# Three fronts of a state-space and expert kernel: new placement numbers for the late work, 32-row products for spreads and exponents, one bias product for the logits

## The chip, the cores and the metric

The kernel runs on all eight cores of one Trainium2 chip. The 64 images are split evenly: each core computes eight of them, and the cores exchange nothing. The metric is the device time of the slowest core, in microseconds (us), as a median of runs.

## The reference

Only the shape of the computation matters here. `x` is 64 images of 64 channels on 32 x 32 pixels.

```python
x = x + _L0_conv_ref(_gn(x), ...)          # diagonal recurrence over 63 steps
t = _to_tokens(x)                          # 1024 tokens of 64 channels per image
t = t + _L1_attn_ref(_ln_t(t), ...)        # two state-space passes, forward and backward
t = t + _L1_ffn_ref(_ln_t(t), ...)         # eight experts, the best two per token
x = _from_tokens(t, x)

def _mamba3(x, in_proj, conv_w, conv_b, A_log, dt_bias, D, norm_w, out_proj):
    z, xbc, dt = jnp.split(x @ in_proj, [D_INNER, D_INNER + CONV_DIM], axis=-1)
    xbc = silu(causal convolution of xbc, 4 taps)
    xh, Bm, Cm = jnp.split(xbc, [D_INNER, D_INNER + D_STATE], axis=-1)
    dt = softplus(dt + dt_bias)
    y = _ssd(xh, dt, -jnp.exp(A_log), Bm, Cm) + xh * D     # chunked scan
    yg = y * silu(z)
    return (yg * rsqrt(mean(yg * yg) + EPS) * norm_w) @ out_proj

def _L1_ffn_ref(x, router_w, router_b, expert_w, expert_b):
    router_probs = softmax(x @ router_w + router_b)
    top_p, top_i = top_k(router_probs, 2); top_p = top_p / sum(top_p)
    expert_out = einsum('bnd,edc->bnec', x, expert_w) + expert_b
    return sum over the chosen two of top_p * expert_out
```

## The kernel before, in words

A core holds its eight images as four pairs (`NB` = 4); the two images of a pair (`b`) and the two directions of the scan (`e`) make four streams `q = 2 * e + b`. After the diagonal recurrence, each pair goes through a **front** (projections, convolution, step sizes, exponents, transposes), then through **chunks** (eight chunks of 128 tokens of the scan), then through **late work**: root mean square, output projection, residual, second layer norm, routing, selection of two experts, expert products. `pairs` interleaves them: front of pair 0, chunks 0, front 1, chunks 1, front 2, chunks 2, front 3, chunks 3, and then the late work of pair 3 alone (`late`). In fronts 1 to 3 the late work of the pair before is issued between the steps of the front. Every engine has its own program with semaphores between them (`await_`), and runs it strictly in order.

The order inside a front is set by a table, `SCHED`. A front of TensorE (PE) walks through 40 **fills** numbered `j`: each computes one 128 x 512 piece into one of four PSUM banks (`j % FB`), and another engine reads it out before fill `j + 4` may write there. The fills are, in order, 4 `bc` and 8 `x` (convolution, two or four fp32 products each), 8 `z`, 8 `e` (exponents: a 0/-1 selection `sele` times the running sums `U`, in bf16), 4 `bt` and 8 `xt` (each four 128 x 128 transposes). ScalarE (ACT) reads fills 0 to 31 out (SiLU, Exp, Copy), VectorE (DVE) reads `xt` and multiplies it by the step sizes (line L1415). After fill `j`, an engine does the steps whose number in `SCHED` is `j`:

```python
for j in range(STEPS):
    if j < NF:
        fill(t, j)
    for f in OWN.get(j, ()):
        f(t, before)
    if before is not None:
        for f in LATE.get(j, ()):
            f(before, t)
```

The late steps that the prediction speaks of, in the order of their dependence, with lines of the profile: squares and means (ACT L1061, PE L602), roots (ACT L1067, L1070), output projection (PE L602 with `sb_wout`), scaling and sum (DVE L1428, L1433), `turn_sum` (PE transposes L631), residual (DVE L1442), layer norm (DVE L1321 to L1346, with ACT L986 and a power on GpSimd, POOL L1707), `turn_experts` (PE transposes L525), copies (ACT L1075), `route` (PE L648 bias, L649 logits), `select` (21 small DVE operations, L1466 to L1486), `turn_shares` (PE L658), copies (ACT L1084), and the **expert loop**. The loop has eight steps (`ex0` to `ex8`): two **spreads** (PE L667, each takes a share of an expert to 128 rows by 512 tokens, in PSUM bank 4 or 5), two DVE products of tokens and shares (L1499), and a sum (PE L683). A spread must wait until DVE has read its bank:

```python
u, g, b = UNITS[i]
if i >= 2:
    await_(pe, scaled, t, i - 1)
mm(ps[:, 4 + i % 2, :], share_of[:, b, g, :], SHARES_T[:, HALF * u:HALF * u + HALF],
   start=True, stop=True).then_inc(spread_mm.sem, 1)
```

The step sizes of the pair's own front are a second thread, mostly on DVE: two scans (L1368), splitting into bf16 parts (L1374 to L1379), rows for GpSimd (L1382, then POOL L1699), decays to the chunk's end (L1387, then ACT L1049), and `dt_rows` (L1401), whose result `Z` PE transposes into banks 4 and 5 (`turn_dt`, L525) and ACT copies to `ZT`. The chunks begin on PE with masks (L838) and decays (L845), when the last `xt` product and all of `ZT` are there. In `late`, the spreads (L788) have four banks, and the sums are L809.

## Time and profile before

| what | us |
|---|---|
| median of three runs | 648.74 (647.05 to 649.37) |
| time of the profiled execution | 650.2 |
| its span, slowest core (core 3) | 648.4 |
| spans of the eight cores | 644.4 to 648.4 |
| PE busy in the span | 523.9 (81%) |
| DVE, ACT, POOL busy | 434.0, 332.3, 251.8 |

The time of the profiled execution is 1.8 us more than its span, and 1.5 us above the median of the runs. In the profile, "PE" is a product on TensorE and "PEld" the load of its weights; L numbers are lines of the kernel. An fp32 product shows as two or four records, so a count behind "x" is often a multiple of the number of instructions. The clock that TensorE was granted stands as a share of 2.4 GHz. In the span, front 1 runs from 243.1 to 315.6, front 2 from 364.8 to 437.7, front 3 from 486.1 to 559.6, and the late work of the last pair from 601.8 to the end.

### The profile page before, as it was taken

What the parts mean: (1) busy time and instruction counts of PE and PEld (TensorE: products, weight loads), DVE (VectorE), ACT (ScalarE), POOL (GpSimd) and SP (SyncE); (2) the same over time, 40 slices, a digit from 0 to 9 for tenths busy, and PEclk for the clock granted to TensorE, in tenths of its full rate; (3) what the DMA queues carried; (4) which work ended last, traced back from release to release, by engine and by line L of the source; (5) the groups of instructions that cost most, each with busy time, mean ns of one, the idle gap of its engine ahead of it and who ended that gap; (6) DMA issues with size and microseconds to landing.
All of it is one profiled execution on the core that took longest, in us unless ns stands there. A gap on an engine that the chain in (4) does not pass through costs nothing.

```text
span 648.4 us, 19002 instructions; the slowest of 8 cores (644.4 to 648.4 us)
## 1 busy us (share of the span) xinstructions
PE 523.9 (81%) x8040; PEld 323.3 (50%) x8040; DVE 434.0 (67%) x894; ACT 332.3 (51%) x738; POOL 251.8 (39%) x349
## 2 busy tenths in 40 slices
PE   0059999728987879979898998998879979898477
PEld 0057776612356662445476533636762435486251
DVE  0647778635527975867778565876965868686774
ACT  0065555446474578582345885604578572257310
POOL 0114565300626860332377207107750332397000
PEclk9999999857876989989888898796889889899879
DMA  8300001110500100620110023201000620100021
...
DMA packets 10574, 24.35 MB, mean 38 GB/s; under 512 B 2524, under 2 KB 5752, under 8 KB 9464
## 3 DMA queue, kind: packets, MB, share of 16 engines
...
q10 hardware_dynamic: 1536, 1.55, 1.0%
...
## 4 chain that ended last, share of the span: by engine, by line
PE 55%; DVE 22%; ACT 12%; issue 5%; POOL 2%; ACTq 2%; DMA 1%; DVEq 0%; POOLq 0%
PE ps L476 9%; PE ps L580 8%; PE ps L858 5%; PE ps L873 5%; PE ps L602 4%; PE ps L683 3%; DVE sb_work L1620 3%; PE ps L575 3%; PE ps L525 3%; PE ps L882 2%; PE ps L667 2%; PE ps L591 2%; DVE sb_work L1327 2%; DVE sb_work L1415 2%; PE ps L557 1%
## 5 line engine op out<-in xcount | busy, mean ns | idle before, releaser
L1199 ACT ACTIVATE sb_work<-ps 128x512 f32<-128x512 f32 x128 | 71.4, 600 | 61.5 <-PE ps L845 61.4
L476 PE MATMUL ps<-sb_work 64*64 64x128 f32 (+31 forms) x2536 | 81.9, 266 | 4.6 <-issue 2.4
L1620 DVE TENSOR_TENSOR sb_work<-sb_work,ps 128x512 f32<-128x512 f32 x96 | 61.3, 682 | 34.4 <-ACT sb_work L1204 21.9
L1699 POOL TENSOR_TENSOR sb_work<-sb_work,sb_hdelta 128x512 bf16<-128x512 f32 x32 | 37.3, 1201 | 111.6 <-DVE sb_work L1382 111.6
L476 PEld LDWEIGHTS ps<-sb_work 64*64 64x64 f32 x2536 | 66.5, 140 | 14.9 <-DVE sb_work L1303 10.3
L1734 POOL TENSOR_TENSOR sb_work<-sb_work 128x256 f32<-128x256 f32 x64 | 48.5, 778 | 45.9 <-DVE sb_work L1415 45.9
L580 PE MATMUL ps<-sb_work,sb_wc 128*128 128x512 f32 x128 | 64.8, 662 | 0.0
L858 PE MATMUL ps<-sb_work 32*128 32x128 f32 x256 | 52.6, 332 | 6.7 <-DVE sb_work L1620 6.3
L1742 POOL TENSOR_TENSOR sb_work<-sb_work 128x512 f32<-128x512 f32 x32 | 40.8, 1276 | 39.8 <-ACT sb_work L1199 39.8
L1759 POOL TENSOR_TENSOR sb_work<-sb_work 128x256 f32<-128x256 f32 x64 | 46.7, 750 | 13.7 <-DVE sb_work L1638 13.6
L873 PE MATMUL ps<-sb_work 128*32 128x128 f32 x1024 | 43.4, 322 | 10.4 <-DVE sb_work L1638 8.9
L1681 POOL TENSOR_TENSOR sb_work<-sb_work 128x128 f32<-128x128 f32 (+30 forms) x62 | 24.6, 397 | 62.9 <-ACT sb_work L981 36.9
L858 PEld LDWEIGHTS ps<-sb_work 32*128 32x128 f32 x256 | 39.6, 216 | 18.7 <-PE ps L858 8.1
L580 PEld LDWEIGHTS ps<-sb_work,sb_wc 128*128 128x128 f32 x128 | 25.8, 208 | 35.7 <-issue 35.0
L1028 ACT ACTIVATE sb_work<-ps,sb_cols 128x512 f32<-128x512 f32 x48 | 31.5, 684 | 22.8 <-PE ps L580 21.4
L1309 DVE TENSOR_TENSOR ps<-ps,sb_work 64x128 f32<-64x128 f32 (+30 forms) x124 | 33.4, 269 | 13.9 <-ACT sb_work L981 9.5
L873 PEld LDWEIGHTS ps<-sb_work 128*32 128x32 f32 x1024 | 32.4, 128 | 18.9 <-DVE sb_work L1638 10.9
L1713 POOL TENSOR_TENSOR sb_work<-sb_work 128x1024 f32<-128x1024 f32 x8 | 18.7, 2357 | 54.5 <-DVE sb_work L1411 54.5
L1499 DVE TENSOR_TENSOR sb_work<-sb_work,ps 128x512 f32<-128x512 f32 x48 | 30.8, 684 | 11.2 <-PE ps L667 11.2
L525 PE MATMUL ps<-sb_ident,sb_work 128*128 128x128 f32 x120 | 24.8, 357 | 14.1 <-DVE sb_work L1346 10.4
L975 ACT ACTIVATE ps<-ps 128x128 f32<-128x128 f32 (+31 forms) x63 | 14.9, 236 | 40.4 <-PE ps L476 40.4
L1638 DVE SCALAR_TENSOR_TENSOR sb_work<-sb_work,sb_cols,ps 128x256 f32<-128x256 f32 x64 | 28.4, 477 | 9.9 <-PE ps L882 9.8
...
## 6 DMA issues: line engine op xcount, KB each, us to landing
...
```

Source lines behind the costliest of these rows:

```text
L476: ins = mm(to(h), w[rows, m], rhs[rows], start=start, stop=stop, skip_group_check=True, tile_position=(C * h, C * (h ^ GATE_AT[g][2])))
L525: t = nc.tensor.transpose(dst[:, Q * (k % KH):Q * (k % KH + 1)], src[:, Q * k:Q * k + Q], ident[:])
L580: ins = mm(o, wc[:, e, jj, 0:DI], xs[:, a:a + HALF], start=jj == 0, stop=jj == 1)
L858: ins = mm(ps[:, 4, Q * q:Q * q + Q], BCS[p0:p0 + 32, b, Q * c:Q * c + Q], C4[p0:p0 + 32, q, Q * c:Q * c + Q], start=True, stop=True, tile ...
L873: ins = mm(ps[hs, bank, ys], XDT[:, q, c, hs], LMS[k % 2][:, q, h, :], start=q % 2 == 0, stop=k == 0, skip_group_check=True, tile_position ...
L1199: do(LMS[k % 2][:, q, :, :], ps[:, q, :].rearrange("p (h t) -> p h t", h=HEADS), ACT.Exp, bias=0.0).then_inc(exp_done.sem, 1)
L1309: tt(ig[mine], gate(GATE_I, n, h, N), GG[par][other, 0:N], ALU.mult).then_inc(ig_done, 1)
L1620: tt(LM[:, q, :, :], LM[:, q, :, :], ps[:, 4, Q * q:Q * q + Q].unsqueeze(1).to_broadcast([P, HEADS, Q]), ALU.mult).then_inc(m_done.sem, 1)
L1699: tt(V[:, k, :, :], W2[:, Q * k:Q * k + Q].unsqueeze(1).to_broadcast([P, HEADS, Q]), hdelta[:].unsqueeze(2).to_broadcast([P, HEADS, Q]), A ...
L1734: tt(hv(XDEC[:, k % 2, 2 * e:2 * e + 2, :]), hv(XDT[:, 2 * e:2 * e + 2, c, :]), ZT[:, c, 2 * e:2 * e + 2, HEADS:2 * HEADS].unsqueeze(3).to ...
L1742: tt(LM, LM, GS[k % 2].unsqueeze(1).to_broadcast([P, HEADS, Q]), ALU.mult).then_inc(mp_done.sem, 1)
L1759: tt(SZ[:, qs, cs], SZ[:, qs, cs], XC[:, qs, cs], ALU.mult).then_inc(yg_done.sem, 1)
```

## The change

Four things change.

First, the table `SCHED` has new numbers for almost all late and own steps of the fronts (the `c_` and `e_` rows, for the chunks, keep theirs), and on GpSimd the root of the second norm now comes ahead of the eight products of `decay_rows` instead of behind them.

Second, `turn_dt` with its semaphore is gone from PE and `copy_dt` from ACT. The transposes of `Z` are now two more fills, `("zt", 0, u, 0)`, between `bt` and `xt`, in the four banks of the fills; there are 42 fills. The `e` fills are now ordered by half `u` first.

Third, `e` fills and spreads use 32 rows of weights instead of 128: the other rows of `sele` and `share_of` are zero, so the product is the same. Streams `q` = 0 to 3 lie in four different groups of 32 rows, the spreads of images `b` = 0 and 1 in two.

Fourth, the logits' bias goes to all tokens in one product of 128 columns (64 in `late`) instead of in one of 16 columns for each 128 tokens.

```diff
-    pe_square1=1, pe_square0=2, pe_project1=2, pe_project0=4, pe_turn_sum=9, pe_turn_experts=20, pe_route=21, pe_turn_dt=26,
+    pe_square1=1, pe_square0=2, pe_project1=3, pe_project0=3, pe_turn_sum=5, pe_turn_experts=17, pe_route=20,
...
+        fills += [("e", b, u, e) for u in range(NU) for e in range(2) for b in range(2)]
         fills += [("bt", b, u, 0) for b, u in both]
+        fills += [("zt", 0, u, 0) for u in range(NU)]
...
                 elif what == "e":
                     await_(pe, u_done, t, 1)
-                    ins = mm(o, sele[:, 2 * e + b, :], U[:, us], start=True, stop=True)
+                    rows = stream(2 * e + b)
+                    ins = mm(o, sele[rows, 2 * e + b, :], U[rows, us], start=True, stop=True, skip_group_check=True,
+                             tile_position=(rows.start, 0))
                 else:
-                    src = BCS[:, b, us] if what == "bt" else XC[:, 2 * e + b, us]
+                    if what == "zt":
+                        await_(pe, z_step, t, 2)
+                    src = {"bt": BCS[:, b, us], "zt": Z[:, us], "xt": XC[:, 2 * e + b, us]}[what]
...
+            def bias_of(bank, n):
+
+                mm(ps[:, bank, 0:2 * NE * n].rearrange("p (k e) -> p k e", k=n), ones_bf[:, 0:Q],
+                   biasrow[:].unsqueeze(1).to_broadcast([P, n, 2 * NE]), start=True, stop=False, skip_group_check=True)
...
+            def spread_of(bank, u, g, b):
+
+                rows = slice(32 * b, 32 * b + 32)
+                mm(ps[:, bank, :], share_of[rows, b, g, :], SHARES_T[rows, HALF * u:HALF * u + HALF], start=True, stop=True,
+                   skip_group_check=True, tile_position=(rows.start, 0)).then_inc(spread_mm.sem, 1)
...
             def front(t, before, _):
+
+                if before is not None:
+                    norm_root(before)
                 decay_rows(t, before)
-                if before is not None and SCHED["pool_root"] >= NCH:
-                    norm_root(before)
```

Where the table moves instructions, the engine's own order shows it. **PE in the first half of a front**, from the third `bc` fill on (L575, now L577); L602 are means and output projections, L580 (now L582) `x` fills, L583 (now L585) `z` fills. Before:

```order
L575 MATMUL ps<-sb_work,sb_wc 64x512 x4
L602 MATMUL ps<-sb_work,sb_ones_di 64x512 x4
L602 MATMUL ps<-sb_work,sb_wout 64x512 x4
L575 MATMUL ps<-sb_work,sb_wc 64x512 x4
L580 MATMUL ps<-sb_work,sb_wc 128x512 x2
L602 MATMUL ps<-sb_work,sb_wout 64x512 x4
L580 MATMUL ps<-sb_work,sb_wc 128x512 x10
L631 MATMUL ps<-sb_ident,sb_work 128x128 x8
L580 MATMUL ps<-sb_work,sb_wc 128x512 x4
```

and now:

```order
L577 MATMUL ps<-sb_work,sb_wc 64x512 x4
L602 MATMUL ps<-sb_work,sb_ones_di 64x512 x4
L577 MATMUL ps<-sb_work,sb_wc 64x512 x4
L602 MATMUL ps<-sb_work,sb_wout 64x512 x8
L582 MATMUL ps<-sb_work,sb_wc 128x512 x4
L631 MATMUL ps<-sb_ident,sb_work 128x128 x8
L582 MATMUL ps<-sb_work,sb_wc 128x512 x12
L585 MATMUL ps<-sb_work,sb_wz 128x512 x6
L527 MATMUL ps<-sb_ident,sb_work 128x128 x8
L585 MATMUL ps<-sb_work,sb_wz 128x512 x2
```

`turn_sum` (L631) stood behind the sixth `x` fill (L580, x2 and x10: two products a fill), after both projections; it now stands behind the second, and `turn_experts` (now L527) ahead of the last two `z` fills.

**PE around the expert loop**: L591 (now L597) are `bt`, `zt` and `xt` transposes, L658 (now L663) `turn_shares`, L667 (now L671) spreads, L683 (now L693) sums. Before:

```order
L591 MATMUL ps<-sb_ident,sb_work 128x128 x32
L658 MATMUL ps<-sb_ident_bf,sb_shares 32x128 x32
L667 MATMUL ps<-sb_work,sb_share_of 128x512 x2
L673 MATMUL ps<-sb_work,sb_bpart 128x512 x3
L676 MATMUL ps<-sb_ident,sb_work 128x128 x4
L667 MATMUL ps<-sb_work,sb_share_of 128x512 x2
L683 MATMUL ps<-sb_work,sb_expert 64x512 x2
L667 MATMUL ps<-sb_work,sb_share_of 128x512 x2
L683 MATMUL ps<-sb_work,sb_expert 64x512 x2
```

and now:

```order
L597 MATMUL ps<-sb_ident,sb_work 128x128 x16
L663 MATMUL ps<-sb_ident_bf,sb_shares 32x128 x32
L597 MATMUL ps<-sb_ident,sb_work 128x128 x8
L671 MATMUL ps<-sb_work,sb_share_of 128x512 x2
L683 MATMUL ps<-sb_work,sb_bpart 128x512 x3
L686 MATMUL ps<-sb_ident,sb_work 128x128 x4
L671 MATMUL ps<-sb_work,sb_share_of 128x512 x2
L693 MATMUL ps<-sb_work,sb_expert 64x512 x2
L597 MATMUL ps<-sb_ident,sb_work 128x128 x4
L671 MATMUL ps<-sb_work,sb_share_of 128x512 x2
L693 MATMUL ps<-sb_work,sb_expert 64x512 x2
L597 MATMUL ps<-sb_ident,sb_work 128x128 x4
```

Four of the eight `xt` fills stood ahead of the shares and four behind the last step but one; now the two `zt` fills stand ahead of the loop, four `xt` fills between its steps and four at its end.

**DVE around `select`**, which begins with L1466 (now L1456): L1346 (now L1336) is the norm's scaling, L1382 (now L1372) the rows for GpSimd, L1387 and L1389 the decays and `Z`, L1401 (now L1391) `dt_rows`. Before:

```order
L1331 TENSOR_REDUCE sb_work<-sb_work 128x16
L1346 SCALAR_TENSOR_TENSOR sb_work<-sb_work 128x1024
L1387 TENSOR_TENSOR sb_work<-sb_work 64x1024 x2
L1389 TENSOR_SCALAR sb_work<-sb_work,sb_cols 128x1024
L1401 SCALAR_TENSOR_TENSOR sb_work<-sb_work,sb_cols 128x1024
L1466 TENSOR_REDUCE sb_work<-ps 128x16
L1467 TENSOR_TENSOR sb_work<-ps,sb_work 128x128
L1468 SCALAR_TENSOR_TENSOR sb_work<-sb_work,sb_rank 128x128
```

and now:

```order
L1369 SCALAR_TENSOR_TENSOR sb_work<-sb_work,sb_cols 128x1024
L1336 SCALAR_TENSOR_TENSOR sb_work<-sb_work 128x1024
L1372 TENSOR_SCALAR sb_work<-sb_work,sb_cols 128x1024
L1377 TENSOR_TENSOR sb_work<-sb_work 64x1024 x2
L1379 TENSOR_SCALAR sb_work<-sb_work,sb_cols 128x1024
L1456 TENSOR_REDUCE sb_work<-ps 128x16
L1457 TENSOR_TENSOR sb_work<-ps,sb_work 128x128
L1458 SCALAR_TENSOR_TENSOR sb_work<-sb_work,sb_rank 128x128
```

and at the end of `select`, where L1489 is the product of tokens and shares and L1405 that of `xt`:

```order
L1478 TENSOR_TENSOR sb_work<-sb_work,sb_shares 128x128
L1476 CAST sb_shares<-sb_work 128x16x8
L1391 SCALAR_TENSOR_TENSOR sb_work<-sb_work,sb_cols 128x1024
L1489 TENSOR_TENSOR sb_work<-sb_work,ps 128x512 x4
L1400 COPY sb_work<-sb_work 128x16
L1401 COPY sb_work<-sb_work 128x16
L1405 TENSOR_TENSOR sb_work<-ps,sb_work 128x512
L1489 TENSOR_TENSOR sb_work<-sb_work,ps 128x512 x2
L1405 TENSOR_TENSOR sb_work<-ps,sb_work 128x512
```

`dt_rows` stood ahead of `select` and now stands behind it, and the splitting (L1364 to L1369) now comes between the norm's variance and its scaling.

## Rows read from the trace of the kernel before

**Rows 1.** Busy time of each engine in four stages: front 0, front 1, front 2, front 3

```profile
core 3: us, PE busy (x) PEld busy (x) DVE busy (x) ACT busy (x) POOL busy (x), PEclk, DMA share, GB/s
148.70:196.60 47.90, 43.19 (x164) 19.83 (x164) 24.34 (x26) 26.50 (x42) 14.96 (x10) 0.83 0.20 44
...
243.10:315.60 72.50, 67.40 (x338) 30.22 (x334) 51.03 (x80) 40.48 (x63) 18.33 (x14) 0.94 0.20 44
...
364.80:437.70 72.90, 68.69 (x338) 31.16 (x334) 51.04 (x80) 41.11 (x64) 18.36 (x14) 0.91 0.20 44
...
486.10:559.60 73.50, 67.17 (x338) 29.52 (x334) 51.96 (x80) 40.31 (x63) 18.34 (x14) 0.94 0.20 44
```

**Rows 2.** The same view, front 2 from 409.0 to 415.6

```profile
409.00:415.60 6.60, 6.55 (x26) 4.47 (x27) 5.10 (x15) 5.94 (x13) 0.00 (x0) 0.50 0.57 136
```

**Rows 3.** PE in order of time, front 2: start, length, instructions, idle time before

```profile
383.23 9.63 PE L580 MATMUL ps<-sb_work,sb_wc 128*128 128x512 f32 x20
392.69 1.23 PE L631 MATMUL ps<-sb_ident,sb_work 128*128 128x128 f32 x8
...
405.32 1.09 PE L525 MATMUL ps<-sb_ident,sb_work 128*128 128x128 f32 x8 [0.69 <-DVE sb_work L1346]
...
411.93 1.91 PE L525 MATMUL ps<-sb_ident,sb_work 128*128 128x128 f32 x8
...
418.41 0.63 PE L658 MATMUL ps<-sb_ident_bf,sb_shares 128*32 128x128 bf16 x32
420.01 0.61 PE L667 MATMUL ps<-sb_work,sb_share_of 128*128 128x512 bf16 x2 [0.97 <-ACT sb_work L1084]
...
434.50 1.97 PE L591 MATMUL ps<-sb_ident,sb_work 128*128 128x128 f32 x16
...
437.74 0.28 PE L838 MATMUL ps<-sb_mask,sb_ident_bf 32*32 32x128 bf16 x16 [0.26 <-DVE sb_work L1415]
437.95 0.39 PE L845 MATMUL ps<-sb_work 32*128 32x512 bf16 x4
```

**Rows 4.** One step of the expert loop in front 2, PE and then DVE

```profile
423.52 0.61 PE L667 MATMUL ps<-sb_work,sb_share_of 128*128 128x512 bf16 x2
424.07 1.08 PE L683 MATMUL ps<-sb_work,sb_expert 128*64 128x512 f32 x4
...
424.02 1.28 DVE L1499 TENSOR_TENSOR sb_work<-sb_work,ps 128x512 f32<-128x512 f32 x2 [0.33 <-PE ps L667]
```

**Rows 5.** DVE in order of time, front 2

```profile
379.11 4.59 DVE L1368 TENSOR_TENSOR_SCAN sb_work<-sb_reset,sb_work 64x1024 f32<-64x1024 f32 x2
...
384.94 1.28 DVE L1433 TENSOR_TENSOR sb_work<-sb_work 128x512 f32<-128x512 f32 x2
...
390.24 0.81 DVE L1382 TENSOR_SCALAR sb_work<-sb_work,sb_cols 128x1024 f32<-128x1024 f32 x1
393.49 1.29 DVE L1442 TENSOR_TENSOR sb_work<-sb_work,ps 128x512 f32<-128x512 f32 x2 [2.44 <-PE ps L631]
...
404.04 1.23 DVE L1346 SCALAR_TENSOR_TENSOR sb_work<-sb_work 128x1024 f32<-128x1024 f32 x1 [3.40 <-POOL sb_work L1707]
...
410.06 1.28 DVE L1401 SCALAR_TENSOR_TENSOR sb_work<-sb_work,sb_cols 128x1024 f32<-128x1024 f32 x1 [1.62 <-ACT sb_work L1049]
411.26 0.28 DVE L1466 TENSOR_REDUCE sb_work<-ps 128x16 f32<-128x128 f32 x1
```

**Rows 6.** ACT in order of time, front 2

```profile
377.60 1.28 ACT L1067 ACT_TABLE_LOAD   x1
...
391.38 1.23 ACT L1042 ACTIVATE sb_work<-sb_work,sb_ucol 128x1024 bf16<-128x1024 f32 x1
```

**Rows 7.** PE in order of time, expert loop of the last pair

```profile
630.52 1.91 PE L809 MATMUL ps<-sb_work,sb_expert 128*64 128x512 f32 x4 [0.91 <-DVE sb_work L1601]
...
639.97 0.61 PE L788 MATMUL ps<-sb_work,sb_share_of 128*128 128x512 bf16 x2
640.50 1.08 PE L809 MATMUL ps<-sb_work,sb_expert 128*64 128x512 f32 x4
```

**Rows 8.** Groups of instructions by line, front 2: busy us, mean ns, idle before

```profile
L648 PEld LDWEIGHTS ps<-sb_biasrow,sb_ones_bf 128*128 128x128 bf16 x8 | 1.5, 184 | 0.9 <-ACT sb_work L1075 0.9
```

More of the change, by code:

```diff
@@ L592, in fill @@
                 ins.then_inc(fill_mm.sem, 1)
-            def turn_dt(t):
-                await_(pe, z_step, t, 2)
-                for k in range(NCH):
-                    turn(ps[:, 4 + k // KH, :], Z, k, z_T)
             def by_images(bank, w, src, e, u):
@@ L724, in front @@
                         fill(t, j)
-                    for f in OWN.get(j, ()):
-                        f(t, before)
                     if before is not None:
```

59 lines of the change are left out of this document (20 added, 39 removed).

## The prediction

> **What bounds the kernel now.** I read the busy times by stage first, then front 2 in order of time on PE, DVE and ACT, because the change touches the three fronts with late work in them, front 0 a little, and the tail. Fronts 1 to 3 last 72.5, 72.9 and 73.5 us and are alike; PE is busy for 67 to 69 us of each, DVE for 51 or 52, ACT for 40 or 41 and POOL for 18 [rows 1]. So PE bounds a front by its sum, but not everywhere by its speed: there is a stretch of 6.6 us at a granted clock of 0.50, the level of 1.2 GHz [rows 2]. What sets the end of a front is the dependent chain of the late work: `turn_sum`, residual and norm, `turn_experts`, route, `select`, shares, expert loop. Everything of the loop must be on PE ahead of the masks at 437.74 [rows 3], since PE runs in order.
>
> The chain has three places where it stands in line without need. `turn_sum` runs at 392.69, behind five `x` fills issued in one row (20 records, 9.63 us, 1.9 us a fill) [rows 3], though DVE had its input ready at 384.94 + 1.28 = 386.2 [rows 5]. DVE starts the residual at 393.49 after 2.44 us of waiting for it [rows 5]. `select` starts at 411.26 right behind L1401, which itself waited 1.62 us for ACT's exponential [rows 5]. The shares go out at 418.41 and the loop begins at 420.01 [rows 3]; from there to the masks are 17.73 us.
>
> **The change part by part, on front 2.**
>
> 1. *`turn_sum` and the residual.* Both projections now come ahead of `x`, and one scan instead of two stands ahead of DVE's second scaling. Two scans take 4.59 [rows 5], so one is 2.3. The first projection now waits for one more `bc` fill, about as long as an `x` fill, so the sum is ready at 386.2 - 2.3 + 1.8 = 385.7. PE had both projections, all `bc` and one `x` behind it at 383.23, and ends a second `x` at 385.1 [rows 3], so it turns the sum at once. The second scan, 2.3 us, then stands ahead of the residual, which starts at about 387.9: 5.6 us earlier than 393.49 [rows 5].
> 2. *Norm.* From residual to scaling are 404.04 - 393.49 = 10.55 us [rows 5]. Of this nothing was lost to the GpSimd products, so moving the root ahead of them is worth nothing by itself; it is needed now, because the residual is earlier than they are. The split, 390.24 - 386.2 = 4.0 us of DVE [rows 5], now lies beside the root on GpSimd (3.40 us of idle DVE are there [rows 5]) and sticks out by about 0.7. Scaling begins at 387.9 + 10.55 + 0.8 = 399.2: 4.8 earlier. The rows for GpSimd, L1382, end near 401 instead of 391.05; the products they feed are wanted at the masks only, some 34 us on, and cost nothing.
> 3. *To `select`.* `turn_experts` finds PE inside a pair of `z` fills (0.5), and ACT copies its result behind the row of `U` (L1042, 1.23 [rows 6]). From `turn_experts` (405.32 [rows 3]) to `select` are 5.94 us; L1401 leaves this way, and the eight loads of bias weights (1.5 us busy, 184 ns each, all but one [rows 8]) leave `route`, of which I count 0.4 as visible. I take 5.8 us and a start at 406.7: 4.5 earlier than 411.26.
> 4. *To the loop.* `select` to shares lasts as before, but the two `zt` fills now lie between shares and loop; they wait for L1401, 1.28 us long [rows 5], behind `select`. They are 8 transposes; eight of L525 take 1.09 us at the full clock and 1.91 at half [rows 3]. ACT's copy of the shares (1.6 us from 418.41 to 420.01 [rows 3]) runs beside them. The loop would start at 415.75: 4.26 earlier.
> 5. *In the loop.* Before, a step is 1.55 us: spreads 0.55, sum 1.0, DVE 1.28 with 0.33 idle [rows 4]. Four `xt` fills move into it, 4 x 0.49 on PE [rows 3] and 4 x 0.64 on DVE (half of 1.28 [rows 4]). A step with one of them is 1.28 + 0.64 = 1.92 us on DVE, and DVE becomes the bound for four of eight steps. By adding it up step by step I get 19.75 us from the first spread to the masks, 2.0 more than 17.73. Left of the 4.26: 2.25.
> 6. *Spreads in 32 rows.* Four products in four row groups (L845) last 0.39 us together [rows 3], two full ones 0.61 [rows 4], so that a full one adds 0.22 and one beside another nothing. In the fronts I count this at nothing: the second spread of a step waits until DVE has read its bank, so it can't run beside the first; if the loop is not DVE-bound, at most 0.22 a step.
> 7. *The clock.* PE now has a light stretch from about 403 (small `e` products, waits for ACT) to 411, so the half clock that rows 2 show will fall on the `bt` transposes, the shares and `zt`. Sixteen and eight transposes at half clock would be 1.6 + 0.8 more [rows 3], of which the wait for `select` hides most. I take 0.7 lost. Bounds: 0, and 3.4 if the whole stretch of 6.6 falls on the loop.
>
> Removed on ACT: three of four table loads of 1.28 us near 377 [rows 6]. ACT waits for PE's `x` fills there, so I count nothing. `z`, `e` and C4's DMAs keep their order.
>
> Net: front 2, 2.25 - 0.7 = 1.5. The same schedule for the others gives 1.1 for front 1 (72.5) and 2.1 for front 3 (73.5) [rows 1], together 4.7 gained.
>
> *Front 0* has no late work to move. It loses the early `turn_dt`, gets two more fills ahead of `xt`, and `U` goes behind more of `z`. Its clock is already 0.83 over the stage [rows 1]. Between 0 and 2 us lost (two fills at half clock, 1.91 [rows 3]); I take 1.0.
>
> *The tail* (`late`) has four banks for its spreads, so both of a step can run together. A step is 640.50 - 639.97 = 0.53 of spreads and 1.0 of sum on PE [rows 7] against 1.28 on DVE [rows 4]: one product of 0.22 less makes it 1.31. Six steps give 1.3, the first of them at half clock 0.2 more, and the bias in `late` about 0.3: 1.8 gained, between 0.5 and 2.5.
>
> The Trainium skill (TensorEngine Tiling (Array Packing), Key Properties) says that changing the tiling mode drains the engine, which speaks against 32-row spreads between 64-column sums. The trace does not show a drain between L838 in 32 x 32 and L845 in 32 x 128: they start 0.21 us apart [rows 3], and the old spreads and sums already differ in mode. By the rule the tail would gain nothing.
>
> **Sum**: 4.7 - 1.0 + 1.8 = 5.5 us off the profiled execution's 650.2, or 644.7; that execution lies 1.5 above the median of the runs, so the median goes from 648.74 to **643.2**.
>
> **Rivals.**
>
> *The lead stays whole.* If DVE and PE overlap in the loop better than I add up, and the half clock falls where PE waits, each front keeps 4.3: 3 x 4.3 + 1.8 = 14.7, 634.0. For it: PE's sum in the loop does not grow. Against it: 16 products of tokens and eight of `xt` are 24 x 0.64 = 15.4 us of DVE in one row with PE's. Chance 0.12.
>
> *The loop swallows the lead.* The two threads meet in the loop in every front, and what starts earlier takes longer: fronts gain nothing, front 0 loses 1.0, the tail gains 1.8: 647.9, no change. Against it: my addition leaves 2.25. Chance 0.16.
>
> *The half clock falls into the loop* (slower). PE is light for about 8 us ahead of it. At half clock a sum takes 1.91 instead of 1.08 [rows 7]. A stretch of 6.6 us [rows 2] inside the loop costs 3.3, so each front loses 1.1 net, front 0 loses 2: 648.7 + 3.3 + 2.0 - 1.8 = 652.2. It decides from 4.5 us of half clock inside the loop on. For it: that stretch exists already. Against it: the transposes ahead of the loop follow each other closely. Chance 0.12.
>
> *A drain at each change into 32 rows* (slower). If it is a whole latency, 0.39 - 0.22 = 0.17 us in and out, 32 steps cost 32 x 0.34 = 10.9 in place of the 1.3 of the tail: 648.7 - 4.2 + 10.9 = 655. The 0.21 us above speak against it. Chance 0.03. This is the rule of the Trainium skill named above (TensorEngine Tiling (Array Packing), Key Properties); the trace so far disagrees.
>
> **Numbers.** The forecast has 0.57. About 0.5% is what a measurement of this kernel can tell from no change, here 3.2 us: faster means below 645.5, slower above 652. Most of the forecast, and the first rival, lie below: 0.65 faster. Same 0.21, slower 0.14. The range reaches from most of the way to the first rival, 636.0, to 650.5, where the swallowed lead and front 0's worst fit in; the forecast's own range is 640.5 to 646.5.
>
> **What would show it.** Right: `turn_sum` some 6 us nearer to the front's beginning, residual start to norm scaling 11 to 11.5 us, first spread about 51 us after the front's first `dt` product instead of 55, loop to masks near 19.7, no step with an `xt` under 1.9 us, steps of the tail at 1.3. Wrong: a front over 73 us; a granted clock of 0.50 inside the loop; a loop of 18 us or less; 1.5 us steps in the tail.

## The result and the profile after

The changed kernel takes 659.35 us (657.65 to 674.42), the kernel before in the same rounds 649.06 (647.05 to 649.51): a ratio of 1.0156, with a 95% interval of 1.0123 to 1.0189. In one of the changed kernel's four executions (674.42) the cores of one die ran at a lower clock, and the ratios here and below compare executions without that. The change makes the kernel **slower by 1.6%, some 10 us**, where 643.2 was forecast and 650.5 was the end of the range. The profiled execution takes 657.65, its span is 655.8 on core 7. The traces of the two kernels come from chips whose clocks differ a little: before had a granted clock of 0.81 from 389 to 403 in front 2, and likewise in each of its four fronts (12 to 15 us on cores 0 to 3, 5 to 13 on the others), which a later trace of the same kernel does not have. So stages are compared below in a pair from one chip, where the ratio is 1.0179 (1.0155 to 1.0202). On the chip of the first four experiments most cores (in a_full_rows half of them), by their spans and clocks those of the kernel before too, spent 110 to 132 us at 0.81, so that what was left open there was run again on others.

First the busy times of the stages of the changed kernel (front 0 to front 3), then pieces of front 2, in the columns of [rows 1]:

```profile
core 7: us, PE busy (x) PEld busy (x) DVE busy (x) ACT busy (x) POOL busy (x), PEclk, DMA share, GB/s
149.70:197.30 47.60, 42.12 (x168) 19.67 (x168) 24.34 (x26) 26.40 (x42) 14.95 (x10) 0.84 0.20 44
246.30:320.80 74.50, 67.23 (x348) 29.94 (x345) 54.51 (x80) 37.88 (x61) 21.50 (x15) 0.93 0.20 44
369.70:445.30 75.60, 68.14 (x331) 30.66 (x327) 54.29 (x80) 37.70 (x61) 21.31 (x14) 0.91 0.19 43
491.80:566.20 74.40, 67.11 (x336) 29.90 (x332) 54.30 (x80) 37.99 (x61) 21.31 (x14) 0.93 0.20 44
410.40:417.00 6.60, 5.11 (x19) 3.32 (x19) 6.22 (x13) 5.81 (x13) 6.31 (x6) 0.50 0.51 123
417.20:420.50 3.30, 0.89 (x35) 0.54 (x33) 2.98 (x10) 0.62 (x3) 0.00 (x0) 1.00 0.01 2
420.80:427.20 6.40, 5.86 (x23) 4.01 (x23) 1.68 (x3) 1.23 (x4) 0.00 (x0) 0.50 0.00 0
```

Fronts 1 to 3 last 74.5, 75.6 and 74.4 us against 72.5, 72.9 and 73.5 [rows 1]. PE's work is no longer, DVE's is by 3 us and POOL's by 3, for the same instructions. Below, front 2 has two stretches at 0.50 (1.2 GHz) with 3.3 us between them in which PE did 0.89 us of work, where before has one [rows 2]. Added up over the eight cores of the calm pair below, a front has on average 12.4, 12.4 and 10.6 us at 0.50, where before has 6.8, 6.4 and 6.8. Then the trace in order of time, front 2, DVE, POOL and PE, and at the end PE in the expert loop of the last pair (start, length, instructions, idle time before):

```profile
392.80 1.28 DVE L1432 TENSOR_TENSOR sb_work<-sb_work,ps 128x512 f32<-128x512 f32 x2
...
404.06 1.23 DVE L1336 SCALAR_TENSOR_TENSOR sb_work<-sb_work 128x1024 f32<-128x1024 f32 x1 [0.85 <-POOL sb_work L1695]
...
405.93 3.19 DVE L1377 TENSOR_TENSOR sb_work<-sb_work 64x1024 f32<-64x1024 f32 x2
409.16 1.42 DVE L1379 TENSOR_SCALAR sb_work<-sb_work,sb_cols 128x1024 f32<-128x1024 f32 x1
410.50 0.28 DVE L1456 TENSOR_REDUCE sb_work<-ps 128x16 f32<-128x128 f32 x1
...
411.65 0.29 DVE L1459 TENSOR_REDUCE sb_work<-sb_work 128x16 f32<-128x128 f32 x1
411.98 0.69 DVE L1460 TENSOR_TENSOR sb_work<-sb_work 128x128 f32<-128x128 f32 x1
412.70 1.01 DVE L1461 SCALAR_TENSOR_TENSOR sb_work<-sb_work 128x128 f32<-128x128 f32 x1
...
419.91 1.28 DVE L1391 SCALAR_TENSOR_TENSOR sb_work<-sb_work,sb_cols 128x1024 f32<-128x1024 f32 x1
...
400.04 3.91 POOL L1695 TENSOR_TENSOR sb_work<-sb_work,sb_half 128x16 f32<-128x16 f32 x1
406.10 10.61 POOL L1687 TENSOR_TENSOR sb_work<-sb_work,sb_hdelta 128x512 bf16<-128x512 f32 x8 [2.14 <-DVE sb_work L1372]
...
419.93 0.63 PE L663 MATMUL ps<-sb_ident_bf,sb_shares 128*32 128x128 bf16 x32 [2.41 <-DVE sb_shares L1476]
421.34 1.94 PE L597 MATMUL ps<-sb_ident,sb_work 128*128 128x128 f32 x8 [0.78 <-DVE sb_work L1391]
423.21 0.61 PE L671 MATMUL ps<-sb_work,sb_share_of 32*128 32x512 bf16 x2
...
426.85 0.61 PE L671 MATMUL ps<-sb_work,sb_share_of 32*128 32x512 bf16 x2
...
445.35 0.28 PE L837 MATMUL ps<-sb_mask,sb_ident_bf 32*32 32x128 bf16 x16 [0.94 <-DVE sb_work L1405]
...
638.55 1.98 PE L808 MATMUL ps<-sb_work,sb_expert 128*64 128x512 f32 x4 [0.70 <-DVE sb_work L1591]
...
640.99 1.77 PE L808 MATMUL ps<-sb_work,sb_expert 128*64 128x512 f32 x4
...
646.11 0.39 PE L671 MATMUL ps<-sb_work,sb_share_of 32*128 32x512 bf16 x2
...
647.44 0.39 PE L671 MATMUL ps<-sb_work,sb_share_of 32*128 32x512 bf16 x2
```

Count from the first dt product, 369.73 here and 364.77 before. The residual (L1432) starts at 23.1 instead of 28.7, the scaling (L1336) at 34.3 instead of 39.3, and `select` (L1456) at 40.8 instead of 46.5 [rows 5]: the lead is there. Then it goes. POOL makes its eight products (L1687) from 406.10 on, for 10.61 us. The first 4.4 us of them lie beside L1377 and L1379, which take 3.19 and 1.42 (2.46 and 0.75 in a_pool_again below, where the products have been moved away), the other 6.2 beside `select`. Of its small operations those that read two tensors in SBUF take up to 1.01 us (L1460, L1461), while the reductions keep 0.29. `select` ends at 419.9, after 9.4 us. PE waits 2.41 us for it, turns the shares at 50.2 instead of 53.6, then waits again for the two `zt` fills, and the first spread is at 53.5 instead of 55.2. The loop, 423.21 to 445.35, lasts 22.1 us instead of 17.7; its first step (L671, L683, L686) takes 3.64 us at half clock, 1.98 before.

The other calm traces come from chips on which the kernel before takes 647.5 to 648.3. Stages, each the mean of the eight cores of one trace, from first dt product to first mask product and on to the next first dt product. "Chunks 3" is the rest of the span, tail included; the clock is the mean granted one of the cores.

| kernel | front 0 | chunks 0 | front 1 | front 2 | front 3 | loop of front 1 | chunks 3 | clock | ratio to before |
|---|---|---|---|---|---|---|---|---|---|
| before_again | 44.3 | 47.0 | 72.8 | 72.7 | 72.9 | 17.8 | 89.2 | 0.901 | 1 |
| after_again | 47.1 | 49.1 | 75.2 | 75.0 | 74.7 | 21.7 | 89.5 | 0.876 | 1.0179 |
| a_e_full | 47.1 | 49.1 | 75.6 | 74.6 | 74.5 | 22.1 | 89.7 | 0.881 | 1.0173 |
| a_pool_again | 47.5 | 49.1 | 71.1 | 71.4 | 71.4 | 20.9 | 90.0 | 0.888 | 0.9983 |
| a_zt_again | 47.2 | 49.1 | 71.3 | 71.2 | 71.7 | 17.6 | 89.5 | 0.886 | 0.9968 |
| a_zt_ahead_pool | 47.4 | 48.7 | 69.6 | 69.7 | 70.2 | 17.7 | 89.9 | 0.887 | 0.9921 |
| a_both_e_full | 45.6 | 46.6 | 69.5 | 70.0 | 70.2 | 17.6 | 88.9 | 0.900 | 0.9851 |
| a_best_u | 45.0 | 46.5 | 69.8 | 69.8 | 70.0 | 17.6 | 90.9 | 0.897 | 0.9837 |
| b_new_products | 45.1 | 46.4 | 74.1 | 74.3 | 74.2 | 17.6 | 90.1 | 0.885 | 1.0141 |
| b_e_rows | 45.5 | 47.0 | 74.2 | 74.1 | 74.2 | 17.7 | 90.0 | 0.885 | 1.0116 |
| b_spread_rows | 44.3 | 47.2 | 72.5 | 72.7 | 72.6 | 17.6 | 89.5 | 0.895 | 1.0016 |
| b_bias | 44.6 | 47.2 | 72.5 | 72.7 | 73.2 | 17.8 | 88.7 | 0.902 | 0.9992 |

Second line less first: fronts 1 to 3 lose 2.4, 2.3 and 1.8, front 0 2.8, chunks 0 2.1, all else under 0.5.

### The profile page after: what moved, and what is told of

It is laid out like the page before. It is cut to its first block, busy times and chain, and to the rows that moved or that the text cites. A ratio compares the mean times of both kernels' runs of the same rounds, so it can differ in the third digit from the quotient of the medians.

```text
span 655.8 us, 18938 instructions; the slowest of 8 cores (653.7 to 655.8 us)
## 1 busy us (share of the span) xinstructions
PE 527.2 (80%) x8013; PEld 328.3 (50%) x8013; DVE 440.9 (67%) x894; ACT 321.3 (49%) x729; POOL 260.3 (40%) x349
## 4 chain that ended last, share of the span: by engine, by line
PE 52%; DVE 27%; ACT 10%; issue 5%; POOL 3%; ACTq 2%; DMA 1%; DVEq 0%; POOLq 0%
PE ps L478 9%; PE ps L872 5%; PE ps L857 5%; PE ps L582 4%; PE ps L597 4%; PE ps L693 3%; PE ps L881 3%; PE ps L602 3%; PE ps L577 3%; DVE sb_work L1610 3%; PE ps L527 2%; POOL sb_work L1695 2%; PE ps L671 2%; PE ps L844 1%; PE ps L559 1%
## 5 line engine op out<-in xcount | busy, mean ns | idle before, releaser
L1189 ACT ACTIVATE sb_work<-ps 128x512 f32<-128x512 f32 x128 | 71.4, 599 | 68.3 <-PE ps L844 68.2
L478 PEld LDWEIGHTS ps<-sb_work 64*64 64x64 f32 x2536 | 67.9, 143 | 14.9 <-DVE sb_work L1293 10.2
L1723 POOL TENSOR_TENSOR sb_work<-sb_work 128x256 f32<-128x256 f32 x64 | 48.5, 778 | 39.3 <-DVE sb_work L1405 39.3
L1687 POOL TENSOR_TENSOR sb_work<-sb_work,sb_hdelta 128x512 bf16<-128x512 f32 x32 | 42.1, 1348 | 44.2 <-DVE sb_work L1372 44.2
L857 PE MATMUL ps<-sb_work 32*128 32x128 f32 x256 | 53.7, 338 | 5.9 <-DVE sb_work L1610 5.7
L582 PE MATMUL ps<-sb_work,sb_wc 128*128 128x512 f32 x128 | 56.5, 595 | 0.0
L1748 POOL TENSOR_TENSOR sb_work<-sb_work 128x256 f32<-128x256 f32 x64 | 46.6, 748 | 13.4 <-DVE sb_work L1628 13.4
L872 PE MATMUL ps<-sb_work 128*32 128x128 f32 x1024 | 45.3, 332 | 7.6 <-DVE sb_work L1628 6.0
L597 PEld LDWEIGHTS ps<-sb_ident,sb_work 128*128 128x128 f32 x224 | 33.4, 178 | 23.0 <-issue 15.0
L597 PE MATMUL ps<-sb_ident,sb_work 128*128 128x128 f32 x224 | 40.3, 342 | 5.6 <-ACT sb_work L1031 3.3
L1299 DVE TENSOR_TENSOR ps<-ps,sb_work 64x128 f32<-64x128 f32 (+30 forms) x124 | 33.3, 269 | 14.6 <-ACT sb_work L980 10.2
L1489 DVE TENSOR_TENSOR sb_work<-sb_work,ps 128x512 f32<-128x512 f32 x48 | 30.6, 682 | 14.5 <-PE ps L671 14.5
L582 PEld LDWEIGHTS ps<-sb_work,sb_wc 128*128 128x128 f32 x128 | 23.6, 189 | 30.6 <-issue 28.2
L1628 DVE SCALAR_TENSOR_TENSOR sb_work<-sb_work,sb_cols,ps 128x256 f32<-128x256 f32 x64 | 28.7, 477 | 11.2 <-PE ps L881 11.2
```

The lines of the kernel that those rows point to most:

```text
L478: ins = mm(to(h), w[rows, m], rhs[rows], start=start, stop=stop, skip_group_check=True, tile_position=(C * h, C * (h ^ GATE_AT[g][2])))
L582: ins = mm(o, wc[:, e, jj, 0:DI], xs[:, a:a + HALF], start=jj == 0, stop=jj == 1)
L597: ins = nc.tensor.transpose(o[:, Q * k:Q * k + Q], src[:, Q * k:Q * k + Q], ident[:])
L857: ins = mm(ps[:, 4, Q * q:Q * q + Q], BCS[p0:p0 + 32, b, Q * c:Q * c + Q], C4[p0:p0 + 32, q, Q * c:Q * c + Q], start=True, stop=True, tile ...
L872: ins = mm(ps[hs, bank, ys], XDT[:, q, c, hs], LMS[k % 2][:, q, h, :], start=q % 2 == 0, stop=k == 0, skip_group_check=True, tile_position ...
L1189: do(LMS[k % 2][:, q, :, :], ps[:, q, :].rearrange("p (h t) -> p h t", h=HEADS), ACT.Exp, bias=0.0).then_inc(exp_done.sem, 1)
```

## The experiments

**GpSimd beside VectorE.** The theory: POOL's products, which by the prediction "cost nothing" where they now lie, make `select` long. The rival: half clock and work moved into the loop cost, and a longer `select` fills a wait. First, in the changed kernel, POOL waits for the end of `select`:

```diff
                     norm_root(before)
+                    await_(pool, sel_step, before, sel_step.per)
                 decay_rows(t, before)
```

> The changed kernel; on GpSimd the eight decay products of a front (L1687 in the changed kernel) wait until `select` of the pair ahead is through. Theory 1 (GpSimd's products slow VectorE's small operations, select takes 9.4 us instead of 6.6 because they lie beside each other): select back at 6.6 us, the rows L1377 and L1379 back at 2.46 and 0.75, first spread 2 to 2.5 us sooner, 6 to 8 us off the whole: 651.5 to 653.5. Theory 2 (what costs is the half clock and the work that was moved into the expert loop, the longer select only fills a wait): select gets shorter or not, the first spread stays where it is, 657.5 to 659.5. Whichever holds, the loop from first spread to masks stays at 20.9 to 22.1 us.

Measured: 660.27 (646.24 to 666.15) beside 660.0 for before, which settles nothing, but front 2 took 71.15 us. Once more, on a calm chip:

> The changed kernel with GpSimd's products behind select, once more, since the first comparison had no fast pair. Its fronts were 71.15 us then instead of 74.3 to 75.7, which is 3.2 to 4.5 a front: 1.0179 of before less 10 to 12 us is 0.999 to 1.003. If the clock takes the gain back elsewhere: 1.008 or more.

Measured: 0.9983 (0.9969 to 0.9997), just below the 0.999 to 1.003 expected. **One wait takes back all of the loss.** DVE, POOL and PE around the end of `select` in front 2:

```profile
402.07 0.29 DVE L1461 SCALAR_TENSOR_TENSOR sb_work<-sb_work 128x128 f32<-128x128 f32 x1
...
407.03 2.17 DVE L1391 SCALAR_TENSOR_TENSOR sb_work<-sb_work,sb_cols 128x1024 f32<-128x1024 f32 x1
411.16 1.28 DVE L1489 TENSOR_TENSOR sb_work<-sb_work,ps 128x512 f32<-128x512 f32 x2 [1.96 <-PE ps L671]
...
407.07 9.01 POOL L1687 TENSOR_TENSOR sb_work<-sb_work,sb_hdelta 128x512 bf16<-128x512 f32 x8 [12.79 <-DVE sb_shares L1476]
...
410.67 0.39 PE L671 MATMUL ps<-sb_work,sb_share_of 32*128 32x512 bf16 x2
```

`select` starts at 40.4 and is done at 47.0; its operations are back at 0.29. Now L1391 lies beside POOL and takes 2.17 instead of 1.28, and the loop's product L1489, of SBUF and PSUM, stays at 1.28 for two. On the mean of the cores the first spread comes at 50.3 instead of 53.5. The loop is shorter by 0.8 too: PE no longer waits for `select`, and every front on every core now has one stretch at 0.50, of 6.8 us, and no second one in the loop. Theory 1 holds, and half of the rival with it: half clock in the loop did cost, and it went when the wait went.

The same contention put into the kernel before:

```diff
-                    if before is not None and k == SCHED["pool_root"]:
-                        norm_root(before)
...
+                if before is not None:
+                    norm_root(before)
+                    await_(pool, sel_step, before, 1)
                 decay_rows(t, before)
...
```

> The kernel before, with one thing of the change put in: GpSimd makes the root of the norm first and then its eight products, and these wait for the first small operation of `select`, so that they lie on select as in the changed kernel; nothing moves on the other engines. Theory 1 (GpSimd beside VectorE is what makes select long): select 9.3 to 10 us instead of 6.6, fronts 1 to 3 longer by 2 to 2.5 us each, 655 to 657 in all; L1327 (1.96 us in the kernel before, while the products run) falls to 1.22. Theory 2 (GpSimd costs nothing): 649, select 6.6.

Measured: 675.68, a ratio of 1.0234 (1.0192 to 1.0275), twice what was expected. DVE and POOL in front 2, on a core without a stretch at 0.81:

```profile
408.88 0.90 DVE L1468 SCALAR_TENSOR_TENSOR sb_work<-sb_work,sb_rank 128x128 f32<-128x128 f32 x1
...
410.87 1.01 DVE L1471 SCALAR_TENSOR_TENSOR sb_work<-sb_work 128x128 f32<-128x128 f32 x1
...
422.08 1.27 DVE L1499 TENSOR_TENSOR sb_work<-sb_work,ps 128x512 f32<-128x512 f32 x2
...
408.60 8.36 POOL L1697 TENSOR_TENSOR sb_work<-sb_work,sb_hdelta 128x512 bf16<-128x512 f32 x8 [7.61 <-DVE sb_work L1466]
419.92 4.67 POOL L1711 TENSOR_TENSOR sb_work<-sb_work 128x1024 f32<-128x1024 f32 x2 [2.96 <-DVE sb_work L1411]
```

`select` lasts 11.3 us (408.24 to 419.5), all eight products lie on it, and fronts take 78.0 us instead of 72.7. `select` itself is 4.7 us longer, from which 1.6 go off because it starts sooner (44.9 instead of 46.5); the loop adds 2.2, since PE waits 4.19 us for `select` and then has its first spreads and base at half clock. L1499 beside POOL's L1711 keeps 1.27.

Why `select` starts sooner here shows in two operations of the layer norm, first in the kernel before (before_again, core 4), where POOL's eight products lie beside them, then in b_pool_on_select (core 7), where they do not:

```profile
387.21 0.99 DVE L1323 TENSOR_SCALAR sb_work<-sb_work 128x16 f32<-128x16 f32 x1
388.23 2.02 DVE L1327 TENSOR_TENSOR sb_work<-sb_work 128x1024 f32<-128x1024 f32 x1
...
393.99 1.22 DVE L1327 TENSOR_TENSOR sb_work<-sb_work 128x1024 f32<-128x1024 f32 x1
```

L1323 takes 0.17 there. These two stand in the chain to `select`. So the products cost that chain 1.6 us in the kernel before as well (0.7 in its first trace, where only L1327 met them); beside `select` they cost 4.7.

The Trainium skill (SBUF — State Buffer, Who interferes with whom) says that a VectorE instruction with two SBUF inputs contends with a GpSimd instruction that reads SBUF, that `tensor_reduce` never does on this chip, and that one with a single SBUF input outside the two-port modes does not. These rows agree: 0.69 to 1.01 for two inputs, 0.29 for the reduction, 1.27 for SBUF and PSUM. L1379 and L1323 read one tensor from SBUF and are longer beside POOL too (1.42 for 0.75, 0.99 for 0.17); in which mode they ran, no trace here shows.

**Transposes from the wait for select to behind it.** Decay, `dt_rows`, both `zt` and two `xt` fills ahead of the shares, four `xt` instead of eight in the loop, by the table alone:

```diff
-    act_decay_end=23, dve_dt_rows=11, pe_shares=31, act_shares=31, ex8=39,
-    ex0=33, ex1=33, ex2=34, ex3=35, ex4=36, ex5=37, ex6=37, ex7=37,
+    act_decay_end=19, dve_dt_rows=10, pe_shares=35, act_shares=35, ex8=41,
+    ex0=37, ex1=37, ex2=37, ex3=37, ex4=37, ex5=37, ex6=37, ex7=37,
```

> The changed kernel with other numbers in the table: decay to the chunk's end at 19 on ScalarE, `dt_rows` ahead of select on VectorE, so that both `zt` transposes and two `xt` run on TensorE ahead of the shares, two more ahead of the loop, and four `xt` instead of eight lie in the loop. Theory 1 (two zt and four xt, some 4.3 us of TensorE, were moved from the wait for select to behind it, and that is most of what the early select gained): select starts 2 us later than in the changed kernel, the loop is back at 17.7 to 18.5 us, and 1 to 2 us a front are gained: 653.5 to 656.5. Theory 2 (the loop is long because its first steps run at half clock, wherever the transposes are): loop 20 us or more, 660 to 664.

> The changed kernel with decay, `dt_rows`, zt and two xt ahead of select, once more (0.9991 of before on a chip where nearly all cores had a stretch at 0.81). Its fronts were 71.2 to 71.6: 0.997 to 1.003 of before. If the two edits, GpSimd behind select and this one, do the same thing, it is at the 0.992 of both together; if each has its own part, it is 0.5% above it or more.

Measured: 0.9991 (0.9947 to 1.0034) on the first chip, 0.9968 (0.9953 to 0.9983) on a calm one. `select` starts 3.0 us later than in the changed kernel, the first spread is where it was, at 53.7, and the loop is 17.6 instead of 21.7. So four `xt` transposes and a stretch of half clock were 4 us of the loop. Fronts gain 3.0 to 3.9 us, where 1 to 2 were expected: the table edit alone takes back all of the loss as well. Both edits together:

> The changed kernel with both edits: GpSimd's products behind select, and decay, `dt_rows`, zt and two xt ahead of it. Theory 1 (each of the two costs by itself): select at 43.4 us after the first dt product (43.75 with the table edit alone), lasting 6.6 instead of 8.3, but two TensorE transposes more are waited for, so first spread at 52.5 to 53.5, loop 17.6, fronts 70 to 71: 1 us a front less than with the table edit alone, undisturbed cores 634 to 637. Theory 2 (both edits remove the same wait): fronts 71.2 as with either alone, undisturbed cores 638.

Measured: 0.9921 (0.9894 to 0.9948), **faster than before**. Either edit alone gives 2% and both give 2.6%: they share a part. PE in front 2 goes from the transposes to the shares to the loop:

```profile
405.54 5.44 PE L597 MATMUL ps<-sb_ident,sb_work 128*128 128x128 f32 x32
410.91 0.63 PE L663 MATMUL ps<-sb_ident_bf,sb_shares 128*32 128x128 bf16 x32
...
412.51 0.39 PE L671 MATMUL ps<-sb_work,sb_share_of 32*128 32x512 bf16 x2
```

**The new products.** All three, without the table, without the new `zt` fills, without the change on GpSimd; and each by itself:

> The kernel before with the 32-row `e` fills and spreads and the one bias product, and the old table, the old zt transposes and the old order on GpSimd. If the new products do what I put on them (route 0.4 us shorter a front, tail 1.8): 1 to 3 us faster than before, 0.2 to 0.5%. If a change into 32 rows drains TensorE: 5 us slower or more. If the faster product only lets the clock fall for longer, or the step waits for VectorE anyway: within 1 us of before.

> The kernel before with the `e` fills alone in 32 rows. The three new products together cost 1.4% of it (1.0 to 1.8), and their trace has the granted clock at 0.50 for 6.8 + 6.8 us around the `e` fills and transposes of a front where the kernel before has 3.4 + 3.4, with the first spread at 56.6 us after the first dt product instead of 54.7 to 55. Theory 1 (less of the array at work in the eight `e` products lets the clock fall for longer): this edit alone has those two stretches of 6.8, first spread at 56 to 56.6, fronts 1.2 to 1.6 longer, 0.7 to 1.2% slower. Theory 2 (it is the changes into 32 rows in the expert loop or the bias): within 0.3% of before, stretches of 3.4.

> The kernel before with the spreads alone in 32 rows, in the fronts and in the tail. Theory 1 (`e` products): fronts and their first spread as before, loop 17.5 to 17.8, tail 88 to 90, within 0.3%. Theory 2 (spreads): loop or tail longer by 1 us or more, 0.5% slower or more. If the tail gains what I put on its steps (1.5 us): 0.2% faster.

> The kernel before with the one bias product alone. Theory 1 (`e` products): `route` a little shorter, but select waits for VectorE's own work at 46.5 us anyway: within 0.3%. Theory 2 (a lighter stretch of TensorE between `e` fills lets the clock fall too, seven products and weight loads fewer): stretches of 6.8 at 0.50 in the fronts and 0.5 to 1% slower.

Measured: together 1.0141 (1.0103 to 1.0179), `e` in 32 rows 1.0116 (1.0093 to 1.0140), spreads 1.0016 (1.0000 to 1.0033), bias 0.9992 (0.9972 to 1.0012). The diffs are the third and fourth point of the change, one at a time. What costs is the `e` fills, eight products on an engine that waits for ScalarE there; two in a row take 0.39 us instead of 0.59. On the mean of the cores a front has 11.1 to 11.5 us at 0.50 instead of 6.4 to 6.8, while b_spread_rows and b_bias have 6.0 to 7.7. The granted clock behind the `e` fills in front 2, first the kernel before (before_again), then b_e_rows, both on core 4:

```profile
core 4: us, PE busy (x) PEld busy (x) DVE busy (x) ACT busy (x) POOL busy (x), PEclk, DMA share, GB/s
403.50:406.70 3.20, 3.15 (x13) 2.74 (x14) 2.86 (x11) 2.53 (x7) 0.00 (x0) 0.50 0.43 101
407.00:411.50 4.50, 3.65 (x61) 3.31 (x59) 4.16 (x15) 2.69 (x7) 1.24 (x1) 1.00 0.01 2
```

```profile
400.50:403.90 3.40, 2.95 (x8) 1.18 (x8) 0.49 (x1) 2.22 (x5) 2.73 (x2) 0.50 0.00 0
410.70:414.10 3.40, 3.18 (x11) 1.86 (x11) 3.16 (x9) 2.88 (x7) 0.00 (x0) 0.50 0.73 182
410.90:417.40 6.50, 6.48 (x24) 4.50 (x25) 5.88 (x20) 4.90 (x12) 0.00 (x0) 0.50 0.36 92
```

With the full products the clock is back at 1.00 from 407 on; with the short ones it stays at 0.50 for the whole 6.5 us shown, through the `bt` and `xt` transposes ahead of the shares. PE was busy for 6.48 of those 6.5 us. In these rows its busy time alone does not tell when the clock comes back: behind 3.18 us of 3.4 with `e` products in 32 rows among them (410.7 to 414.1) it stayed at 0.50, behind 2.95 us of 3.4 with `z` fills (400.5 to 403.9) it rose. The first spread comes at 56.5 instead of 55.0. Whether the cause is that fewer rows are at work in the array, or only that the same work leaves other short gaps, these runs do not tell apart.

Such gaps there are. Two `e` fills with eight transposes (L525) between them, first before_again, then b_e_rows, core 4, both at a clock of 1.00:

```profile
397.08 0.39 PE L587 MATMUL ps<-sb_work,sb_sele 128*128 128x512 bf16 x1
397.34 1.09 PE L525 MATMUL ps<-sb_ident,sb_work 128*128 128x128 f32 x8
398.27 0.38 PE L587 MATMUL ps<-sb_work,sb_sele 128*128 128x512 bf16 x1
...
405.26 0.38 PE L588 MATMUL ps<-sb_work,sb_sele 32*128 32x512 bf16 x1
405.68 1.09 PE L525 MATMUL ps<-sb_ident,sb_work 128*128 128x128 f32 x8
406.70 0.38 PE L588 MATMUL ps<-sb_work,sb_sele 32*128 32x512 bf16 x1
```

The transposes begin 0.42 us behind a product in 32 rows and 0.26 behind one in 128; the next product begins 1.02 us behind the transposes' start instead of 0.93. That is what a drain looks like, 0.16 us out of the 32 rows and 0.09 into them. In front 2 of this core the shares come 1.4 us later: the first `bt` transpose is 0.4 later, by such gaps where nothing hides them, and 1.0 is the transposes from there on at half clock (L593 takes 5.01 us, L591 in before_again 4.01).

The spreads make the steps of the tail shorter, as the prediction said; PE there, b_spread_rows:

```profile
629.65 1.98 PE L813 MATMUL ps<-sb_work,sb_expert 128*64 128x512 f32 x4 [0.70 <-DVE sb_work L1605]
...
632.09 1.62 PE L813 MATMUL ps<-sb_work,sb_expert 128*64 128x512 f32 x4
...
637.06 0.39 PE L666 MATMUL ps<-sb_work,sb_share_of 32*128 32x512 bf16 x2
...
638.39 0.39 PE L666 MATMUL ps<-sb_work,sb_share_of 32*128 32x512 bf16 x2
```

A step is 1.33 us (637.06 to 638.39) instead of 1.53 [rows 7]. But the first sum takes 1.98 and the second 1.62, and the tail is not shorter. The kernel before has half clock there too (1.91 in [rows 7]), but less of it: 3.4 us at 0.50 beside these sums on six cores of before_again and none on two, 6.8 on every core of b_spread_rows, as in the changed kernel. So the 32-row spreads, like the `e` fills, came with more half clock. The prediction's last rival, a drain at each change into 32 rows, would have made these steps longer; they are shorter. The old spreads, of 128 columns, and the sums, of 64, already differ in mode, so this does not speak against a drain, only against an added one; the `e` fills, which had stood among transposes of their own mode, do show it.

**The same products in the changed kernel.** All in 128 rows, then `e` alone, then `e` alone on top of both edits:

> The changed kernel with 128 rows of weights again in `e` fills and spreads. If the 32-row products cost a drain at each change of mode: 4 to 10 us faster, 649 to 655. If they gain what I put on the tail: 1 to 1.5 us slower, 660.5. If they do neither: within 0.7 of 659.35.

> The changed kernel (1.0179 of before on such a chip) with the `e` fills alone back in 128 rows. If what they cost in the kernel before (1.2%) is what they cost here: 1.004 to 1.009 of before, with front 0 and the chunks behind it giving 3 us and each front 0.5 to 1. If in the changed kernel the half clock falls where TensorE waits for select anyway, they cost nothing here: 1.015 to 1.018. In between, 1.010 to 1.014, the order and GpSimd hold most of the loss.

> The changed kernel with both edits that gained (GpSimd behind select; decay, `dt_rows`, zt and two xt ahead of it), and the `e` fills in 128 rows again. With both edits alone it was 0.9921 of before. Theory 1 (`e` products in 32 rows let the clock fall): half-clock stretches in the fronts shorter, fronts 68.5 to 69.5 instead of 69.4 to 70.5, 2 to 5 us faster: 0.985 to 0.989 of before. Theory 2 (they do not, or the stretch now lies where TensorE waits): 0.991 to 0.994.

Measured: 1.0178 (1.0096 to 1.0259) on the first chip, which tells only that the 4 to 10 us of a drain are not gained back; 1.0173 (1.0144 to 1.0202), so nothing next to 1.0179; and 0.9851 (0.9833 to 0.9869) after 0.9921. What costs 1.2% in the kernel before costs nothing in the changed one, whose fronts keep their stretches at half clock around the wait for `select` with full products too (10.2 to 11.5 us a front), and 0.7% where that wait is gone. There the gain is in front 0 (47.4 to 45.6) and chunks 0 (48.7 to 46.6), not in fronts 1 to 3, where it was expected.

**Front 0.** `U` ahead of the `z` fills again, there alone:

> The kernel with both edits and `e` in 128 rows (0.9851 of before), and in front 0 alone the row `U` ahead of the z fills again, at step 8. Theory 1 (front 0 is longer because TensorE waits for U and then for the table and Exp): front 0 44.2 to 44.8 instead of 45.6, 0.5 to 1 us faster, 0.983 to 0.985. Theory 2 (front 0 is long because eight xt and two zt transposes stand at its end at half clock, ahead of the masks): no change, 0.985.

Measured: 0.9837 (0.9819 to 0.9855), front 0 at 45.0 instead of 45.6. The intervals overlap, and front 0 is still outside the 44.2 to 44.8 expected; the late `U` is some 0.6 us, if anything. This is the fastest kernel of the study.

**The pair for the table above.**

> The kernel before, unchanged, for a trace from the same chip as the others. In the first call cores of this kernel without a stretch at 0.81 of the clock spanned 638 to 643 us and cores with one 655 to 658. Theory 1 (the fronts' length is set by order and by GpSimd beside VectorE): on such an undisturbed core fronts of 72 to 72.6 us, first spread at 54.7 to 55.3, loop 17.5 to 17.8, as in its first profile. Theory 2 (half of what the first comparison showed was the clock of the chip): fronts under 71 us without the stretches at 0.81.

> The changed kernel, unchanged, on the same chip as the variants. Theory 1 (order and GpSimd): 1.2 to 2% slower than before again; undisturbed cores 650 to 653, fronts 74.3 to 75.7, first spread at 53.4. Theory 2 (clock of the chip): within 0.5% of before, undisturbed cores under 645.

Measured: 645.95 in the one execution of before, and 658.75 beside 647.46 for before in the same rounds (ratio 1.0179, 1.0155 to 1.0202). Fronts of before 72.5 to 73.5, loop 17.5 to 17.8; of the changed kernel 74.3 to 75.8, first spread at 53.1 to 53.8. Theory 1 in both, with cores of the changed kernel at 653.0 to 656.4, a little above what was expected.

## Why the prediction was wrong

1. *`turn_sum` and residual*, 5.6 us earlier: 5.7 between the first two traces. Right there; in the calm pair, where before has no 0.81, it is 4.8 (23.1 for 27.9).
2. *Norm*, scaling 4.8 earlier: 4.9. The number is right, two of its terms are not, and that they cancel is luck. "Of this nothing was lost to the GpSimd products" is wrong by 0.7 us in the trace that it was read from (L1327, 1.96 in the first trace of before and 1.22 in b_pool_on_select) and by 1.6 in the calm one. And the split does not stick out by 0.7: DVE still waits 0.85 us for the root, which beside the split takes 4.6 us on POOL (399.33 to 403.95) instead of 3.3. **The step that failed stands in the same point**: that the products which L1382 feeds "are wanted at the masks only, some 34 us on, and cost nothing". Nobody waits for them, but they are 10.6 us of POOL reading SBUF, and 6.2 of these now lie beside a chain of 21 dependent DVE operations, which takes 2.8 us more. I priced the move by who waits for the result and not by what runs beside it.
3. *To `select`*, 4.5 earlier: 5.7. Better than forecast.
4. *`select` to shares lasts as before*: 9.4 us instead of 6.6. Wrong, by point 2. The two `zt` fills between shares and loop were foreseen, but at 0.24 us (4.5 earlier ahead of them, 4.26 behind); they wait for L1391 and run at half clock, and from shares to loop it is 3.3 us instead of 1.6. First spread forecast at 51, found at 53.5.
5. *The loop*, 19.75: 22.1 in front 2, 21.7 in the mean of front 1. The steps with an `xt` are 1.92 to 2.14, where 1.92 was added up; the first step lost 1.7 to half clock. Two extra us were forecast for the loop and four came, and this is the second term that failed: a_zt_again, which puts the loop back to 17.6, takes back all of the loss without moving GpSimd's products.
6. *32-row products*, nothing in the fronts: right for the spreads there (a loop of 17.6 in b_spread_rows against 17.8). For the `e` fills nothing was written down at all beyond that, and they are 1.2% of the kernel before; in the changed kernel they happened to cost nothing. The drain (0.03) was priced at the spreads, where none is added, and not at the `e` fills, where the trace has it (0.16 us out, 0.09 in). The 0.21 us that were held against it are no proof: in the trace sixteen mask products start within 0.06 us, and then nothing does for 0.16.
7. *The clock*, 0.7 a front: mis-sized. At 0.50 a front has 10.6 to 12.4 us instead of 6.4 to 6.8; fronts with 13.7 us of it take 74.8 to 75.8 us, those with 10.2 take 74.3 to 74.7. The rival "the half clock falls into the loop" (0.12) had the mechanism that came nearest, though its 652.2 is 7 us short. Of the second stretch some 4.2 us lie in the loop here (423.2 to 427.4), a little under the 4.5 from which I let it decide, and 1 to 2 in the fronts where the stretch is 3.4 us long. The light stretch ahead of the transposes, which I had as the cause, explains the first stretch only. The second goes when PE's wait for `select` goes (a_pool_again) and comes when that wait is put in (b_pool_on_select).

*Front 0* lost 2.8 us, forecast 1.0 and at most 2; chunks 0, which were not in the sum, lost 2.1. *The tail*: steps of 1.31 forecast and 1.33 found (646.11 to 647.44), but two sums at half clock (1.98 and 1.77) and a stretch at 0.50 of 6.8 us on every core, where before has 3.4 or none, give it back: 0.2 lost instead of 1.8 gained. Sum in the calm pair: fronts +6.5 where -4.7 was forecast, front 0 +2.8 for +1.0, chunks 0 +2.1 for 0, tail +0.2 for -1.8: 11.6 instead of -5.5.

Much of what front 0 and chunks 0 lost lies in the clock. At 0.50 front 0 has 6.8 or 10.2 us in its second half, where before has 3.4, and chunks 0 have 23.9 us on all eight cores, where before has 13.7 to 20.5. In before_again the cores with 13.7 take 46.4 or 46.5 us for chunks 0, those with 17.1 take 46.9 to 47.1, and the one with 20.5 takes 49.4; in after_again all take 49.0 to 49.3.

The idea of the change was sound: the late work did start 5 to 6 us sooner. With GpSimd out of the way and the transposes back in the wait for `select`, the same table gives 0.9921, with `e` in 128 rows 0.9851 (637.64 beside 647.72). What stays open: why chunks 0 have this longer stretch at half clock with short `e` fills behind both edits but also with full ones in the changed kernel, and what exactly the clock follows.
